# Decoder layer on one core: the first norm's scaling moved to GpSimd, GpSimd's order of a pass rotated, router steps of two batches in one operation each

## The chip, the cores and the metric

The kernel runs on one core of a Trainium2 chip. A core has five engines that work side by side, each through its own list of instructions in order: TensorE (PE: matmuls and transposes), VectorE (DVE), ScalarE (ACT), GpSimd (POOL), and SyncE (SP, which here only starts transfers). They wait for each other through semaphores. Matmuls write to PSUM, eight banks of 128 x 512 floats; VectorE and ScalarE read PSUM and SBUF, GpSimd reads and writes SBUF alone. The metric is the device time of one launch in microseconds; less is better.

## The reference

64 batches of 128 tokens with 256 features go through self-attention, cross-attention with a context, and a mixture of experts, each followed by a layer norm. Cut to what matters here:

```
x  = layernorm(x + attn(x))          # 16 heads of 16, rope, causal softmax      -> x1
x  = layernorm(x + xattn(x, ctx))    # two attentions between x1 and ctx, a gate -> x2
out = layernorm(x + ffn(x))
  ffn: xn     = x2 / rms(x2) * norm_weight
       logits = xn @ router_weight.T + router_bias        # 16 experts
       probs  = softmax(logits)
       idx    = top_k(logits.T, n_tokens / 16)            # each expert picks its tokens
       y      = gelu(xn[idx] @ fc1 + b1) @ fc2 + b2, weighted by probs, scatter-added
```

layernorm(x) is (x - mean) / sqrt(var + 1e-5) over the 256 features. The function before it, attn, is q, k, v = x W + b, rope on q and k, softmax(q k^T / 4 + mask) v, and an output product.

## The kernel before, in words

The program has four parts one after another: `decoder_attention` (all up to x2, the router's logits and probabilities), `choose_tokens`, `run_experts` and `finish`. The change is in `decoder_attention` alone.

Tokens lie on the 128 partitions. The 64 batches are taken in 32 pairs (G = 2, j = 0 and 1 within a pair). The work is a software pipeline written out by hand: `body(i)` of each engine is pass i, for i = -2 to 34, and passes 4 to 29 are a hardware loop. In pass i the engines make the scores and the softmax of pair i in eight steps s = 0 to 7 (four steps for each batch, four heads each), and beside them, spread over the steps, the projection and rope of pair i + 1, the end of self-attention and the cross features of pair i - 1, cross-attention and gate of pair i - 2, and the router of pair i - 3. Each engine runs its list in order, so the place of a call in `body` sets when it can run. Products are made in three passes over a high and a low part of each operand, so most tiles are split: a cast gives the high part and a subtraction the low one.

Names that the steps touch, in the order of a pass (lines of the kernel before):

- VectorE `qk_out` (L1143) adds the bias to the projection and writes `qkb`. GpSimd `rope_products_of` (L462, L463) and `rope_sums` (L474, L475) make `roped` of it. TensorE `transpose_qk` (L610) transposes `roped` in s = 2 (j = 0) and s = 5 (j = 1); ScalarE (L956) and VectorE (L1158) write the two parts of `qkT`, and SyncE stacks them for the scores.
- VectorE `norm1_stats` (L1205, L1207, L1211) adds the residual (`pre1`) and makes mean and variance (`mv1`). GpSimd `norm1_root` (L504, L506) makes 1/sqrt(var + eps), as a sum and a power. VectorE `norm1` (L1221) makes `x1` = (`pre1` - mean) * root, for j = 0 in s = 1 and for j = 1 in s = 4.
- TensorE `transpose_x1` (L698) transposes `x1` of the pair in s = 5, ScalarE (L980, L983) and VectorE `x1T_low` (L1227) write the two parts of `x1T`. Right behind the transposes TensorE's `features(i - 1, 1)` (through L568, out<-in `bank<-cT,wx`) multiplies the context `cT`.
- GpSimd `split_context` (L450, L452) splits the context that SyncE loaded (L390) into the two parts of `cT`. `split_x` (L439, L441) does so for x. `gate_ends` (L485, L486) makes `diff` and `base` for the gate; VectorE's `gate_and_stats` (L1296 and behind) reads them in s = 5 and 6. `keep_x1` (L495), `norm2_roots` (L517 to L527) and `add_bias` (L535) follow.
- TensorE `transpose_xn` (L838) opens the router in s = 0. Its bank 5 is shared with the projections, so it waits for `qkb`. `router` and `router_T` (L848, L862) follow; VectorE `router_maximum` (L1331, L1333) makes logits and their maximum, ScalarE `router_exponentials` the exponentials, VectorE `router_probs` (L1340, L1342, L1343) the probabilities, each once for every batch of the pair.
- `hold_pool` (L278) and `hold_dve` (L274) are tiny operations on a one-element tile that stand between a wait and the step that follows it.

## Time and profile before

| | us |
|---|---|
| median of 3 runs | 1819.66 |
| lowest and highest | 1816.43 and 1822.83 |
| the profiled execution | 1816.95 |
| its span, first to last instruction | 1814.9 |
| busy in the span: TensorE | 1554.8 (86%) |
| VectorE | 1416.1 (78%) |
| ScalarE | 956.0 (53%) |
| GpSimd | 1072.0 (59%) |

How to read it: the busy share is the time in which the engine had an instruction under way. The attention part takes the first 1186 us or so; its steady passes, where the loop repeats, last a little under 35 us each. The clock that TensorE was granted is 1.00 of full speed (2.4 GHz) there. In a timeline a number in brackets behind a row is the time that the engine sat idle before it, and what released it. Starts of successive matmul groups overlap the end of the group before, so distances are best taken from start to start.

### The profile page before, as it was taken

Reading aid. Unit: us, or ns where it says so; the run is one execution under the profiler, and the core shown is the slowest. Engines: PE = TensorE matmul, PEld = TensorE weight load, DVE = VectorE, ACT = ScalarE, POOL = GpSimd, SP = SyncE. Lnnn points to the kernel's source line nnn. Section 1 sums busy time; section 2 is a strip of 40 time slices with the busy share of each in tenths; the row PEclk is TensorE's granted clock in tenths of the full one; section 3 lists DMA queues with packets and bytes.
Section 4 is the critical chain, followed back from the end, with each engine's and each line's share of the span. In section 5 each row is a group of like instructions: output and inputs, shape, how many; then the busy total and the mean of one; then the engine's idle time right before and its main releaser. Section 6 shows DMA issues by size and latency. Waiting matters only on the chain. (4 is left out here: it accounts for less than half of the span.)

```text
span 1814.9 us, 42582 instructions
## 1 busy us (share of the span) xinstructions
PE 1554.8 (86%) x12826; PEld 1390.8 (77%) x12826; DVE 1416.1 (78%) x3454; ACT 956.0 (53%) x2609; POOL 1072.0 (59%) x1467
## 2 busy tenths in 40 slices
PE   5899999999999999999999999634469989999950
PEld 4888988888888888888888888533458878778840
DVE  4578888888888888888888887568758777877835
ACT  2567666666665766666666666300334434433417
POOL 4556656756666665675666663300078888888733
PEclk8899999999999999999999999978779999999975
DMA  5334443443433334343343342010045444454428
GB/s 183 115 103 114 118 120 108 117 120 95 129 114 104 119 117 113 108 117 123 95 131 112 100 119 73 31 31 0 7 158 136 124 133 120 115 139 112 111 45 349
DMA packets 152994, 203.22 MB, mean 112 GB/s; under 512 B 27937, under 2 KB 130209, under 8 KB 147185
## 3 DMA queue, kind: packets, MB, share of 16 engines
q1 hardware_dynamic: 136880, 176.88, 31.3%
q0 software_dynamic: 14336, 17.35, 5.6%
q10 hardware_dynamic: 1728, 8.39, 1.1%
q8 instruction: 24, 0.39, 0.1%
q14 instruction: 26, 0.21, 0.0%
HBM read 134.28 MB, written 68.26 MB: 112 GB/s over the span
## 5 line engine op out<-in xcount | busy, mean ns | idle before, releaser
L937 ACT ACTIVATE probs_a<-bank,nmax 128x128 f32<-128x128 f32 x1024 | 297.7, 400 | 14.4 <-DVE nmax L1167 11.5
L1932 PE MATMUL cbank<-xeT,w 128*128 128x512 f32 x768 | 194.7, 411 | 33.4 <-ACT h_full L1986 27.9
L1986 ACT ACTIVATE h_full<-cbank,b 128x512 f32<-128x512 f32 x128 | 88.0, 688 | 236.3 <-PE cbank L1932 176.7
L1932 PEld LDWEIGHTS cbank<-xeT,w 128*128 128x128 f32 x768 | 148.6, 197 | 74.6 <-ACT h_full L1986 34.5
L1949 PE MATMUL cbank<-w,h 128*128 128x256 f32 x1536 | 183.0, 279 | 0.6 <-DVE h L2030 0.6
L1949 PEld LDWEIGHTS cbank<-w,h 128*128 128x128 f32 x1536 | 179.8, 188 | 1.9 <-DVE h L2030 1.0
L1167 DVE TENSOR_REDUCE nmax<-bank 128x4 f32<-128x512 f32 x256 | 174.6, 682 | 7.3 <-PE bank L626 5.8
L641 PE MATMUL bank<-ident,probs_a 128*128 128x128 f32 x1024 | 154.5, 274 | 0.8 <-ACT probs_T L947 0.7
L626 PE MATMUL bank<-kstack,qstack 128*128 128x256 f32 x512 | 151.2, 377 | 0.0
L641 PEld LDWEIGHTS bank<-ident,probs_a 128*128 128x128 f32 x1024 | 123.0, 142 | 13.6 <-ACT probs_T L947 1.2
L1884 POOL DMA_INDIRECT x_rows<-y,scatter_rows x64 | 106.7, 1667 | 18.2 <-issue 18.2
L2028 DVE CAST h<-h_full 128x512 fp32r<-128x512 f32 x128 | 88.9, 694 | 36.3 <-ACT h_full L1986 35.8
L568 PE MATMUL bank<-wqk,xT 128*128 128x512 f32 x384 | 106.0, 413 | 12.0 <-DVE wv L1135 9.8
L278 POOL TENSOR_TENSOR pool_pad<-eps_col 1x1 f32<-1x1 f32 x128 | 29.5, 231 | 133.8 <-DMA cT_raw<-in_cT 133.4
L626 PEld LDWEIGHTS bank<-kstack,qstack 128*128 128x128 f32 x512 | 98.2, 192 | 9.7
L568 PE MATMUL bank<-wg,mixedT 128*128 128x256 f32 x768 | 103.7, 283 | 2.3 <-DVE mixedT L1279 2.3
L568 PEld LDWEIGHTS bank<-wg,mixedT 128*128 128x128 f32 x768 | 95.7, 188 | 3.6 <-DVE mixedT L1279 3.1
L622 PE MATMUL bank<-mask,ident_bf 128*128 128x512 bf16 x256 | 97.8, 382 | 0.4 <-DMA kstack<-qk_halves 0.3
L462 POOL TENSOR_TENSOR by_cos<-qkb,rope_cos 128x512 f32<-128x512 f32 x64 | 81.5, 1274 | 25.6 <-DVE qkb L1143 25.6
L504 POOL TENSOR_TENSOR rstd<-mv,eps_col 128x1 f32<-128x1 f32 x64 | 12.2, 191 | 137.8 <-DVE mv L1211 137.8
L2030 DVE TENSOR_TENSOR h<-h_full,h 128x512 fp32r<-128x512 f32 x128 | 88.9, 694 | 4.4
L1176 DVE COPY probs_T<-bank 128x512 f32<-128x512 f32 x128 | 87.0, 680 | 5.2 <-PE bank L641 5.2
(258 smaller groups left out, 4431.4 us busy)
## 6 DMA issues: line engine op xcount, KB each, us to landing
qk_halves<-qkT SPq DMA_DIRECT2D x64, 512.0 KB, 2.8
w_raw<-in_w SPq DMA_DIRECT2D x32, 1024.0 KB
qstack<-qk_halves SPq DMA_DIRECT2D x192, 128.0 KB, 2.9
kstack<-qk_halves SPq DMA_DIRECT2D x384, 64.0 KB, 2.9
normed_rows<-row SPq DMA_DIRECT2D x64, 136.0 KB, 1.9
xT_raw<-in_xT SPq DMA_DIRECT2D x64, 128.0 KB, 2.4
xb<-in_x SPq DMA_DIRECT2D x32, 256.0 KB, 2.7
cT_raw<-in_cT SPq DMA_DIRECT2D x32, 256.0 KB, 3.3
```

Of the source, the lines that this page charges most:

```text
L568: last = pe.matmul(out, stationary(a, c), moving(b, c), start=(k == 0 and c == 0), stop=(k == len(PASSES) - 1 and c == chunks - 1))
L622: pe.matmul(bank[t % 2][:], ident_bf[:], mask[:].rearrange("p h k -> p (h k)"), start=True, stop=False)
L626: last = pe.matmul(bank[t % 2][:, k * 2 * T:(k + 1) * 2 * T], qstack[:, j, tile, :], kstack[:, j, :, tile, :], start=False, stop=(k == 1))
L641: last = pe.transpose(bank[2][:, h * T:(h + 1) * T], probs_a[:, t, h], ident[:])
L937: last = act.activation(probs_a[:, t, h], bank[t % 2][:, h * T:(h + 1) * T], ACT.Exp, bias=nmax[:, UNITS * j + t, h:h + 1])
L1167: dve.tensor_reduce(out=nmax[:, UNITS * j + t], in_=bank[t % 2][:].rearrange("p (h k) -> p h k", h=HU), axis=AX_X, op=ALU.max, negate=True ...
L1884: pool.indirect_dma_start(sum_all, bass.IndirectOffsetOnAxis(ap=scatter_rows[:, k, q:q + 1], axis=0), y[:, k, q], None, compute_op=ALU.add ...
L1932: last = pe.matmul(bank[m % 2][:], w1[:, k, a, c, m * P:(m + 1) * P], xeT[:, b, c, :], start=(s == 0 and c == 0), stop=(s == 2 and c == DC ...
L1949: last = pe.matmul(bank[5 + q % 2][:, 0:D], h[:, k, a, m, q * P:(q + 1) * P], w2[:, k, b, m, :], start=(s == 0 and m == 0), stop=(s == 2 a ...
L1986: act.activation(h_full[:, m % 2], bank[m % 2][:], ACT.Gelu, bias=b1[:, k, m:m + 1]).then_inc(gelu_ready, 1)
L2028: dve.tensor_copy(h[:, k, 0, m], h_full[:, m % 2]).then_inc(h_high, 1)
L2030: dve.tensor_tensor(h[:, k, 1, m], h_full[:, m % 2], h[:, k, 0, m].bitcast(F32), ALU.subtract).then_inc(h_ready, 1)
```

## The change

Three things change, all inside `decoder_attention`. The first norm's scaling (`norm1`, one tensor_scalar for each batch) leaves VectorE and becomes the last step of GpSimd's `norm1_root`, behind a `hold_pool`. GpSimd's pass is written in another order: rope of j = 0 and the split of x come first, then both roots with their scalings, the rope of j = 1, and only then the context split and `gate_ends` of j = 0. VectorE's statistics of j = 0 stand one step later (s = 1, where `norm1` of j = 0 stood). And the router's bias, maximum, reciprocal and both products are done for both batches in one operation each, with the counts of the semaphores adapted.

```diff
             def norm1_root(g, j):
...
-                pool.tensor_tensor(rstd1[:, j], rstd1[:, j], minus_half[:], ALU.pow).then_inc(rstd1_ready, 1)
+                pool.tensor_tensor(rstd1[:, j], rstd1[:, j], minus_half[:], ALU.pow).then_inc(rstd1_made, 1)
+                need(pool, kept, g)
+                need(pool, x1T_done, g)
+                need(pool, rstd1_made, n + 1)
+                hold_pool(pool, 1 + j)
+                pool.tensor_scalar(x1[:, j], pre1[:, j], mv1[:, j, 0:1], rstd1[:, j], ALU.subtract, ALU.mult).then_inc(x1_ready, 1)
...
-                norm1_root(i - 1, 0)
                 rope_products_of(i + 1, 0)
                 rope_sums(i + 1, 0)
                 split_x(i + 1, 1)
-                split_context(i - 1)
-                gate_ends(i - 2, 0)
+                norm1_root(i - 1, 0)
                 norm1_root(i - 1, 1)
                 rope_products_of(i + 1, 1)
                 rope_sums(i + 1, 1)
+                split_context(i - 1)
+                gate_ends(i - 2, 0)
                 gate_ends(i - 2, 1)
...
             def norm1_stats(g, j):
...
-                need(dve, rstd1_ready, n - 1)
+                need(dve, x1_ready, n - 1)
                 need(dve, stats1, n + 1)
                 hold_dve(dve)
                 dve.bn_aggr(mv1[:, j], stats[:, 0]).then_inc(var1_ready, 1)
-
-            def norm1(g, j):
...
-                dve.tensor_scalar(x1[:, j], pre1[:, j], mv1[:, j, 0:1], rstd1[:, j], ALU.subtract, ALU.mult).then_inc(x1_ready, 1)
...
-            def router_maximum(g, j):
+            def router_maximum(g):
...
-                dve.tensor_tensor(lg[:, j], bank[5][:, D + j * E:D + (j + 1) * E], br[:], ALU.add).then_inc(lg_step, 1)
-                need(dve, lg_step, n + 1)
-                dve.tensor_reduce(out=lmax[:, j], in_=lg[:, j], axis=AX_X, op=ALU.max, negate=True).then_inc(lmax_ready, 1)
+                dve.tensor_tensor(lg[:], bank[5][:, D:D + G * E].rearrange("p (j e) -> p j e", j=G), br[:].unsqueeze(1).to_broadcast(both),
+                                  ALU.add).then_inc(lg_step, 1)
+                need(dve, lg_step, g + 1)
+                dve.tensor_reduce(out=lmax[:], in_=lg[:], axis=AX_X, op=ALU.max, negate=True).then_inc(lmax_ready, 1)
...
-                dve.tensor_scalar(row[:, j, D:ROW], lexp[:, j], lrec[:, j], None, ALU.mult)
-                dve.tensor_scalar(probs[:, bass.ts(n, 1), :].rearrange("p o e -> p (o e)"), lexp[:, j], lrec[:, j], None, ALU.mult).then_inc(row_ready, 1)
...
+                dve.tensor_tensor(row[:, :, D:ROW], lexp[:], lrec[:].to_broadcast(both), ALU.mult)
+                dve.tensor_tensor(probs[:, bass.ts(g, G), :], lexp[:], lrec[:].to_broadcast(both), ALU.mult).then_inc(row_ready, 1)
...
                     if s == 0:
                         values_out(i - 2, 1, 0)
-                        norm1_stats(i - 1, 0)
                         cross_maxima(i - 2, 0)
                     if s == 1:
                         normalise_heads(i - 1, 1)
                         cross_maxima(i - 2, 1)
-                        norm1(i - 1, 0)
+                        norm1_stats(i - 1, 0)
...
-                        norm1(i - 1, 1)
```

The order of instructions, first GpSimd at the start of a pass. Before (`rstd` is the root, `xT` and `cT` the split x and context):

```order
L504 TENSOR_TENSOR rstd<-mv,eps_col 128x1
L506 TENSOR_TENSOR rstd<-rstd,minus_half 128x1
L462 TENSOR_TENSOR by_cos<-qkb,rope_cos 128x512
L463 TENSOR_TENSOR by_sin<-qkb,rope_sin 128x512
L474 TENSOR_TENSOR roped<-by_cos,by_sin 128x32x8
L475 TENSOR_TENSOR roped<-by_sin,by_cos 128x32x8
L278 TENSOR_TENSOR pool_pad<-eps_col 1x1
L439 CAST xT<-xT_raw 128x2x128
L441 TENSOR_TENSOR xT<-xT_raw,xT 128x2x128
L278 TENSOR_TENSOR pool_pad<-eps_col 1x1
L450 CAST cT<-cT_raw 128x512
L452 TENSOR_TENSOR cT<-cT_raw,cT 128x512
```

and in the changed kernel:

```order
L462 TENSOR_TENSOR by_cos<-qkb,rope_cos 128x512
L463 TENSOR_TENSOR by_sin<-qkb,rope_sin 128x512
L474 TENSOR_TENSOR roped<-by_cos,by_sin 128x32x8
L475 TENSOR_TENSOR roped<-by_sin,by_cos 128x32x8
L278 TENSOR_TENSOR pool_pad<-eps_col 1x1
L439 CAST xT<-xT_raw 128x2x128
L441 TENSOR_TENSOR xT<-xT_raw,xT 128x2x128
L504 TENSOR_TENSOR rstd<-mv,eps_col 128x1
L506 TENSOR_TENSOR rstd<-rstd,minus_half 128x1
L278 TENSOR_TENSOR pool_pad<-eps_col 1x1
L511 TENSOR_SCALAR x<-pre,mv,rstd 128x256
```

The rope of j = 0 is now the first work of the pass, and the root of j = 0 with its scaling (L511) comes after the split of x; the context's split is gone from here.

GpSimd in the middle of the pass, before:

```order
L450 CAST cT<-cT_raw 128x512
L452 TENSOR_TENSOR cT<-cT_raw,cT 128x512
L485 TENSOR_TENSOR diff<-shared 128x256
L486 TENSOR_TENSOR base<-x_kept,shared 128x256
L504 TENSOR_TENSOR rstd<-mv,eps_col 128x1
L506 TENSOR_TENSOR rstd<-rstd,minus_half 128x1
L462 TENSOR_TENSOR by_cos<-qkb,rope_cos 128x512
L463 TENSOR_TENSOR by_sin<-qkb,rope_sin 128x512
L474 TENSOR_TENSOR roped<-by_cos,by_sin 128x32x8
L475 TENSOR_TENSOR roped<-by_sin,by_cos 128x32x8
```

and in the changed kernel, from the root of j = 1 on:

```order
L504 TENSOR_TENSOR rstd<-mv,eps_col 128x1
L506 TENSOR_TENSOR rstd<-rstd,minus_half 128x1
L278 TENSOR_TENSOR pool_pad<-eps_col 1x1
L511 TENSOR_SCALAR x<-pre,mv,rstd 128x256
L462 TENSOR_TENSOR by_cos<-qkb,rope_cos 128x512
L463 TENSOR_TENSOR by_sin<-qkb,rope_sin 128x512
L474 TENSOR_TENSOR roped<-by_cos,by_sin 128x32x8
L475 TENSOR_TENSOR roped<-by_sin,by_cos 128x32x8
L278 TENSOR_TENSOR pool_pad<-eps_col 1x1
L450 CAST cT<-cT_raw 128x512
L452 TENSOR_TENSOR cT<-cT_raw,cT 128x512
```

The split of the context stood ahead of the root and the rope of j = 1, and stands now behind both; the differences for the gate, of both batches, follow it.

VectorE in steps s = 0 and 1, before (`mv` holds mean and variance, `xnmax` and `xbias` belong to cross-attention, `heads` to self-attention):

```order
L1205 TENSOR_TENSOR pre<-bank,xb 128x256
L1207 BN_STATS stats<-pre 128x6
L274 MEMSET dve_pad 1x1
L1211 BN_AGGR mv<-stats 128x2
L1258 TENSOR_REDUCE xnmax<-bank 128x2
L1264 TENSOR_SCALAR xbias<-xnmax,shared 128x1 x2
L1167 TENSOR_REDUCE nmax<-bank 128x4
L1186 RECIPROCAL rec<-bank 128x16
L1188 TENSOR_TENSOR heads<-bank,rec 128x256
L1258 TENSOR_REDUCE xnmax<-bank 128x2
L1264 TENSOR_SCALAR xbias<-xnmax,shared 128x1 x2
L1221 TENSOR_SCALAR x<-pre,mv,rstd 128x256
```

and in the changed kernel:

```order
L1172 TENSOR_REDUCE nmax<-bank 128x4
L1191 RECIPROCAL rec<-bank 128x16
L1193 TENSOR_TENSOR heads<-bank,rec 128x256
L1253 TENSOR_REDUCE xnmax<-bank 128x2
L1259 TENSOR_SCALAR xbias<-xnmax,shared 128x1 x2
L1210 TENSOR_TENSOR pre<-bank,xb 128x256
L1212 BN_STATS stats<-pre 128x6
L274 MEMSET dve_pad 1x1
L1216 BN_AGGR mv<-stats 128x2
L1156 TENSOR_TENSOR v_aug<-bank,bqkv 128x16x16
L1326 TENSOR_TENSOR lg<-bank,br 128x32
L1329 TENSOR_REDUCE lmax<-lg 128x2
```

The statistics (`pre`, `stats`, `mv`) went behind the second cross maximum, to the place of the scaling `x<-pre,mv,rstd`.

## Rows read from the trace of the kernel before

**Rows 1.** Busy us by engine (x instructions), granted TensorE clock; one steady pass.

```profile
700.00:734.60 34.60, 33.66 (x302) 30.47 (x301) 29.87 (x76) 22.71 (x74) 21.71 (x35) 1.00 0.40 115
```

**Rows 2.** Waits of TensorE, 400 to 1100 us: total us, times, longest.

```profile
PE bank L838 <- DVE qkb L1143: 10.6, 20, 0.6
PE bank L610 <- POOL roped L475: 8.0, 20, 0.5
```

**Rows 3.** Timeline of TensorE: start us, length us, line, out<-in, count, idle before.

```profile
686.62 0.65 PE L838 MATMUL bank<-ident,row 128*128 128x128 f32 x4 [0.61 <-DVE qkb L1143]
...
706.51 1.66 PE L568 MATMUL bank<-cT,wx 128*128 128x256 f32 x12
...
719.86 0.99 PE L568 MATMUL bank<-wxv,x1T 128*128 128x258 f32 x6
721.43 0.65 PE L838 MATMUL bank<-ident,row 128*128 128x128 f32 x4 [0.59 <-DVE qkb L1143]
...
728.26 0.44 PE L795 MATMUL bank<-ident,xprobs 128*128 128x128 f32 x2
728.53 0.38 PE L676 MATMUL bank<-ident,heads 128*128 128x128 f32 x2
729.26 0.63 PE L610 MATMUL bank<-ident,roped 128*128 128x128 f32 x4 [0.35 <-POOL roped L475]
```

**Rows 4.** Timeline of TensorE where nothing interrupts it.

```profile
711.43 0.44 PE L676 MATMUL bank<-ident,heads 128*128 128x128 f32 x2
711.63 0.97 PE L568 MATMUL bank<-wxv,cT 128*128 128x258 f32 x6
712.43 1.60 PE L568 MATMUL bank<-x1T,wx 128*128 128x256 f32 x12
```

**Rows 5.** Timeline of ScalarE, from cross copy to the copy of `qkT`.

```profile
728.79 0.38 ACT L1024 ACTIVATE xprobs_T<-bank 128x256 f32<-128x256 f32 x1 [2.78 <-PE bank L795]
...
731.02 0.65 ACT L956 ACTIVATE qkT<-bank 128x512 fp32r<-128x512 f32 x1
```

**Rows 6.** Timeline of VectorE in one pass.

```profile
708.69 0.89 DVE L1227 TENSOR_TENSOR x1T<-x1T_raw,x1T 128x512 fp32r<-128x512 f32 x1 [0.86 <-ACT x1T L983]
...
720.61 0.68 DVE L1143 TENSOR_TENSOR qkb<-bank,bqkv 128x512 f32<-128x512 f32 x1
...
731.70 0.69 DVE L1158 TENSOR_TENSOR qkT<-bank,qkT 128x512 fp32r<-128x512 f32 x1 [0.76 <-ACT qkT L956]
...
733.91 0.18 DVE L1211 BATCH_NORM_AGGREGATE mv<-stats 128x2 f32<-128x6 f32 x1
```

**Rows 7.** Timeline of GpSimd in one pass.

```profile
734.60 0.18 POOL L278 TENSOR_TENSOR pool_pad<-eps_col 1x1 f32<-1x1 f32 x1 [4.21 <-DMA cT_raw<-in_cT]
...
735.41 1.28 POOL L452 TENSOR_TENSOR cT<-cT_raw,cT 128x512 fp32r<-128x512 f32 x1
...
738.07 0.19 POOL L504 TENSOR_TENSOR rstd<-mv,eps_col 128x1 f32<-128x1 f32 x1
...
738.87 1.27 POOL L462 TENSOR_TENSOR by_cos<-qkb,rope_cos 128x512 f32<-128x512 f32 x1
...
742.88 0.74 POOL L485 TENSOR_TENSOR diff<-shared 128x256 f32<-128x256 f32 x1
```

**Rows 8.** Groups of GpSimd by shape, whole program: busy us, mean ns.

```profile
L441 POOL TENSOR_TENSOR xT<-xT_raw,xT 128x256 fp32r<-128x256 f32 x64 | 48.4, 756 | 5.1
...
L506 POOL TENSOR_TENSOR rstd<-rstd,minus_half 128x1 f32<-128x1 f32 x64 | 35.8, 559 | 5.0
...
L439 POOL CAST xT<-xT_raw 128x256 fp32r<-128x256 f32 x64 | 24.7, 387 | 0.0
```

**Rows 9.** Group of VectorE by shape, 400 to 1100 us.

```profile
L1221 DVE TENSOR_SCALAR x<-pre,mv,rstd 128x256 f32<-128x256 f32 x40 | 36.5, 912 | 1.2
```

**Rows 10.** Timeline of TensorE, pass 1.

```profile
71.57 0.63 PE L610 MATMUL bank<-ident,roped 128*128 128x128 f32 x4 [2.31 <-POOL roped L475]
...
81.34 1.11 PE L698 MATMUL bank<-ident,x 128*128 128x128 f32 x4 [2.27 <-DVE x L1221]
```

More of the change, by code:

```diff
@@ L110, in decoder_attention @@
         eps_col = sb("eps_col", [P, 1])
-        pool_pad = sb("pool_pad", [1, 1])
+        pool_pad = sb("pool_pad", [1, 1 + G])
         dve_pad = sb("dve_pad", [1, 1])
@@ L216, in decoder_attention @@
         pool1 = sem("pool1")
-        rstd1_ready = sem("rstd1_ready")
+        rstd1_made = sem("rstd1_made")
         x1_ready = sem("x1_ready")
@@ L274, in hold_dve, with hold_pool @@
             dve.memset(dve_pad[:], 0.0)
-        def hold_pool(pool):
-            pool.tensor_tensor(pool_pad[:], eps_col[0:1, :], eps_col[0:1, :], ALU.add)
+        def hold_pool(pool, place=0):
+            pool.tensor_tensor(pool_pad[:, place:place + 1], eps_col[0:1, :], eps_col[0:1, :], ALU.add)
         block = ctx.enter_context(nc.Block())
@@ L396, in body @@
                         n = G * (i - 3) + j
-                        need(sp, row_ready, n + 1)
+                        need(sp, row_ready, i - 2)
                         sp.dma_start(rows_dram[:, bass.ts(n, 1), :], row[:, j:j + 1, :]).then_inc(row_stored[j], 16)
@@ L602, in transpose_qk @@
                     need(pe, v_ready, G * g)
-                    need(pe, lg_step, G * (g - 3))
+                    need(pe, lg_step, g - 3)
                 else:
@@ L853, in router_T @@
                     return
-                need(pe, lg_step, G * (g + 1))
+                need(pe, lg_step, g + 1)
                 if exists(g + 4):
@@ L1066, in router_exponentials @@
                 n = G * g + j
-                need(act, row_ready, n - 1)
-                need(act, lmax_ready, n + 1)
+                need(act, row_ready, g)
+                need(act, lmax_ready, g + 1)
                 act.activation(lexp[:, j], lg[:, j], ACT.Exp, bias=lmax[:, j], accum_out=lsum[:, j]).then_inc(lexp_ready, 1)
@@ L1211, in norm1_stats @@
                 dve.bn_aggr(mv1[:, j], stats[:, 0]).then_inc(var1_ready, 1)
-            def norm1(g, j):
-                if not exists(g):
-                    return
-                n = G * g + j
-                need(dve, kept, g)
-                need(dve, x1T_done, g)
-                need(dve, rstd1_ready, n + 1)
-                dve.tensor_scalar(x1[:, j], pre1[:, j], mv1[:, j, 0:1], rstd1[:, j], ALU.subtract, ALU.mult).then_inc(x1_ready, 1)
             def x1T_low(g):
@@ L1322, in rms_norm, with router_probs @@
                 dve.scalar_tensor_tensor(row[:, j, 0:D], x2[:, j], rrms2[:, j], nw[:], ALU.mult, ALU.mult).then_inc(xn_ready, 1)
[L1324 removed]
+            def router_maximum(g):
                 if not exists(g):
                     return
[L1327 to L1328 removed]
+                both = [P, G, E]
+                need(dve, lexp_ready, G * g)
                 need(dve, lgT_done, g)
                 need(dve, lg_done, G * (g + 1))
[L1331 to L1335 removed]
+                dve.tensor_tensor(lg[:], bank[5][:, D:D + G * E].rearrange("p (j e) -> p j e", j=G), br[:].unsqueeze(1).to_broadcast(both),
+                                  ALU.add).then_inc(lg_step, 1)
+                need(dve, lg_step, g + 1)
+                dve.tensor_reduce(out=lmax[:], in_=lg[:], axis=AX_X, op=ALU.max, negate=True).then_inc(lmax_ready, 1)
+            def router_probs(g):
                 if not exists(g):
                     return
[L1338 to L1343 removed]
+                both = [P, G, E]
+                need(dve, lexp_ready, G * (g + 1))
+                dve.reciprocal(lrec[:], lsum[:]).then_inc(lrec_ready, 1)
+                need(dve, lrec_ready, g + 1)
+                dve.tensor_tensor(row[:, :, D:ROW], lexp[:], lrec[:].to_broadcast(both), ALU.mult)
+                dve.tensor_tensor(probs[:, bass.ts(g, G), :], lexp[:], lrec[:].to_broadcast(both), ALU.mult).then_inc(row_ready, 1)
             def body(i):
@@ L1351, in body @@
                         v_out(i, 1)
-                        for j in range(G):
-                            router_maximum(i - 3, j)
+                        router_maximum(i - 3)
                     if s == 3:
@@ L1378, in body @@
                     if s == 4:
-                        for j in range(G):
-                            router_probs(i - 3, j)
+                        router_probs(i - 3)
                         v_out(i + 1, 0)
-                        norm1(i - 1, 1)
                         gate_out(i - 2, 0)
```

7 lines of the change are left out of this document (removed).

## The prediction

> **What bounds the kernel now.** I read the busy times by stretch first. In one steady pass of the attention loop (34.6 us, two batches) TensorE is busy 33.66 us, VectorE 29.87, ScalarE 22.71, GpSimd 21.71, at a granted clock of 1.00 [rows 1]. The reader should see that TensorE has under 1 us of idle time a pass, so nothing done to another engine can give more than that idle time unless it was setting it. Then who TensorE waited for: over 700 us (20 passes) it waited for two things only, 10.6 us for VectorE's `qkb` before the transposes of `row` (L838), and 8.0 us for GpSimd's `roped` before the transposes of L610 [rows 2]. Call them gap 1 (s = 0) and gap 2 (s = 2). Last the timelines of one pass, to see what each gap is hung on [rows 3 to 7].
>
> The idle time understates a gap, since matmuls overlap. Undisturbed, the six matmuls after L676 start 0.20 us after it and the next group 0.80 us after those (711.43, 711.63, 712.43) [rows 4]. With gap 1 the distance is 721.43 - 719.86 = 1.57, so it costs 0.77; with gap 2 it is 729.26 - 728.53 = 0.73, so it costs 0.53 [rows 3]. The transposes right after a gap seem slower too (0.65 and 0.63 for four); I add 0.05 and 0.03 for that, an estimate, and take 0.82 and 0.56. Gap 1 averages 10.6/20 = 0.53 idle, 0.06 less than in this pass, so both together are worth about 1.32 us a pass.
>
> **Gap 2 goes: -0.56.** `rope_products` of j = 0 stood behind `norm1_root`, which waited for VectorE's statistics. It now opens GpSimd's pass. `qkb` ends at 720.61 + 0.68 = 721.29 [rows 6]; rope takes 742.88 - 738.87 = 4.01 [rows 7]; `roped` is there at 725.3, and TensorE wants it at 728.53 + 0.20 = 728.73. The first norm's statistics of j = 0 (a sum, bn_stats and bn_aggr) move one step later on VectorE, ahead of `v_out` and the router's maximum, for which L610 also waits; the norm that leaves and the router maximum that is halved pay for them. I cost that at nothing. If it were late, gap 2 would only be kept, and as shown next that changes nothing in the sum.
>
> **A new wait: TensorE for the context, +0.70 + X.** This is the step I see against the change. `split_context` made `cT` early, between the two ropes. Now it comes after both roots, both norm steps and the second rope, and the first product of `features(i-1, 1)` (L568, cT) needs it in s = 5. The chain, in this pass:
> - ScalarE's copy L1024 follows TensorE's L795 at 728.26; from there ScalarE works without a gap up to `qkT` at 731.02 [rows 5]. VectorE waits for that (0.76), does `qkT` at 731.70 and has the statistics of j = 1 at 733.91 + 0.18 = 734.09 [rows 6]. This hangs on L795, not on L610, so the end of gap 2 doesn't make it earlier.
> - GpSimd starts the root about 0.1 later, 734.19. Root: 738.87 - 738.07 = 0.80, plus 0.24 for the pad and its wait (estimate; the pad alone is 0.18) [rows 7]. The norm step then starts at 735.23 and takes X, of which 0.05 overlaps what follows.
> - Second rope 4.0 (its 4.01 a little less, with fewer VectorE steps beside it), context from pad to end 735.41 + 1.28 - 734.60 = 2.09 [rows 7], TensorE's start 0.14 after the release (721.29 to 721.43). Sum: 735.23 - 0.05 + 4.0 + 2.09 + 0.14 = 741.41 + X.
> - TensorE comes to the product at 706.51 + 34.81 (the pass from 686.62 to 721.43) = 741.32, less 0.56 for gap 2 = 740.76 [rows 3]. Stall: 0.65 + X, and 0.05 for slower matmuls behind it: 0.70 + X.
>
> The transfer of `cT` itself is no part of it: `split_x` of j = 1, for which its queue waits, is earlier than before, and the copy landed by 734.60 already [rows 7].
>
> **Gap 1 goes too: -0.76 on average.** It is set by VectorE's stretch that begins when ScalarE hands over `x1T` (708.69, after a wait of 0.86) and ends with `qkb` [rows 6]. That start follows TensorE's transposes of s = 4 and 5, which stand ahead of the new stall, so VectorE's stretch stays put while TensorE is pushed back by 0.14 + X. Whatever the change saves on VectorE before 708.69 (two norm steps of 912 ns on average [rows 9], which is long for 256 elements, four small router products made two, two small operations less in the maximum) only lengthens that 0.86 us wait: cost and gain nothing. VectorE's limit is gap 2's 0.56 earlier than now, hence no pass can gain more than about 0.55.
>
> **X, one tensor_scalar of 128x256 on GpSimd.** The trace before has none. From below: its cast of 128x256, one tensor in, 387 ns. From above: its tensor_tensor of that shape, two tensors in, 756 ns [rows 8]; farther, a two-input step of twice the size, 1.27 us [rows 7]. It reads one tensor and two numbers per partition, so I go with the cast plus 0.1: X = 0.49.
>
> The rows put one tensor in at 387 ns and two at 756. The Trainium skill (GPSIMD Engine Reference, section 3.1) has a rule for this: a body of at most two operations runs at 1.03 cycles per element, which with a fixed part as in the cast's row would be an estimate of about 0.4 us, the cast's own time. By the rule the sum would be 2.6 us lower than by my X.
>
> **Sum.** A pass changes by 0.70 + X - 1.32 = X - 0.62; with X = 0.49 by -0.13. All three parts exist in passes 2 to 30, 29 of them: -3.8 us. In pass 1 TensorE waited 2.31 us for `roped` and 2.27 us for x1, whose root stood behind the context [rows 10]. Both go; the product behind them, which began at about 82.1 (81.34 and most of the transposes' 1.11), now waits for the context. L610 starts 2.55 earlier, at 69.02; in the steady pass the context is ready 741.41 + X - 728.73 = 12.7 + X after that, here about 1.6 less (estimate: ScalarE has no cross-attention work yet): 80.6, so -1.5 us, between 0 and -4. The drain after pass 30 swaps a few tenths either way (context later by 0.3, router chain shorter by 0.3): 0. Total -5.3 us. The profiled execution took 1816.95 us (span 1814.9), so its like would take 1811.6. It lies 2.7 under the median of the three timed runs, 1819.66; from that median I get 1814.
>
> **Rivals.**
> - A, the new stall is smaller than I work out, as each of eight terms may be 0.1 off, or X is at the cast's 0.39. Then gap 1 becomes the limit: at best 29 x -0.55 - 1.6 = -17.6, 1802 us. For it: the chain has estimates only at the GpSimd links. Against: rope and context are 6.1 us of rows that repeat in every pass.
> - B, slower: the norm step on GpSimd is dear, and stands in the chain that TensorE now waits for. The price is 29 us per us of X. With X = 1.27, as two passes over the tile would take, 29 x 0.65 - 0.8 = +18, 1838 us. If the step is held up by one VectorE step of 0.69 (the `qkb` of j = 1, which falls there), X is 1.18 and the time 29 x 0.56 - 0.8 = +15.4, 1835 us. It decides from X = 0.85, where the sum passes +5.4; from X = 0.9 the differences of j = 0, which now come after the context, would be late for VectorE as well. For it: a one-element power takes GpSimd 559 ns, more than the whole cast [rows 8], so its operations aren't all alike; and the same norm step on VectorE takes 912 ns with GpSimd at work beside it [rows 9]. Against: cast and subtraction have steady times, and the VectorE steps around 735 read PSUM. For the holding up the Trainium skill has a rule (SBUF — State Buffer, "Who interferes with whom"): the two engines share a port pair, and whoever comes second is blocked for the whole instruction, but only by a VectorE step in a two-port mode or with two SBUF inputs. By that rule the 912 ns are blocked time, which agrees with the row, and the new place is free.
> - C, the order does nothing that can be measured: with X = 0.75 the old gaps and the new one cancel (29 x 0.13 - 1.3 = +2.5, 1822 us). Against: it needs the dearer row.
>
> **How the numbers follow.** What a measurement of this kernel can tell from no change is 0.3%, 5.5 us. Forecast (X between 0.4 and 0.6, the chain as worked out, 1811 to 1818) 0.42, A 0.18, C 0.22, B 0.18. The forecast's middle lies at the bound itself, so I split it, 0.28 faster and 0.14 the same. Faster: 0.28 + 0.18 = 0.46. Same: 0.14 + 0.22 = 0.36. Slower 0.18. The range takes in A, C and half of B: 1802 to 1830.
>
> **What would show it.** In the changed profile: no TensorE wait for `roped` at L610, no wait for `qkb` at L838, and a new one of 1.1 us a pass at the first product with cT, released by GpSimd's subtraction L452. The norm step on GpSimd near 0.5 us. VectorE some 3 us a pass less busy, its wait for `x1T` from 0.86 to over 2 us. TensorE's pass 34.65 against 34.8 us. The prediction is wrong if L838 still waits (then the stall is shorter than I say), if the statistics of j = 1 come at another time after L795 than 5.8 us, or if VectorE waits for `base`.

## The result and the profile after

The changed kernel takes 1836.17 us, median of 10 runs (1830.73 to 1847.31). The kernel before takes 1820.53 us in the 10 runs beside it. The ratio is 1.0093, with a 95% interval of 1.0072 to 1.0113. I had predicted 1814 us, and had given "slower" a chance of 0.18; the time lies above my range (1802 to 1830).

One steady pass of the changed kernel, in the columns of [rows 1]:

```profile
700.00:735.40 35.40, 34.08 (x310) 30.62 (x302) 29.19 (x69) 22.58 (x73) 24.58 (x40) 1.00 0.38 112
```

The pass is about 35.4 us long where it was 34.8, at the same clock of 1.00. TensorE's busy time is little more than the 33.66 us of [rows 1], GpSimd's rose from 21.71 to 24.58. The waits between 400 and 1100 us, as in [rows 2] (us in total, times, longest):

```profile
DVE headsT L1200 <- ACT headsT L977: 23.2, 20, 1.2
PE bank L573 <- POOL cT L452: 22.2, 19, 1.2
DVE nmax L1172 <- PE bank L631: 16.0, 19, 0.9
PEld bank L819 <- ACT shared L1042: 7.9, 20, 0.4
```

Lines of TensorE, ScalarE and VectorE have moved by 5: L573 was L568, L615 was L610, L843 was L838. Both waits of [rows 2] are gone, and one for the context (`cT`) took their place, 1.17 us a pass. GpSimd's timeline of the part that leads to it, against [rows 7]:

```profile
706.01 0.19 POOL L504 TENSOR_TENSOR rstd<-mv,eps_col 128x1 f32<-128x1 f32 x1 [3.51 <-DVE mv L1216]
706.27 0.57 POOL L506 TENSOR_TENSOR rstd<-rstd,minus_half 128x1 f32<-128x1 f32 x1
707.02 0.18 POOL L278 TENSOR_TENSOR pool_pad<-eps_col 1x1 f32<-1x1 f32 x1 [0.17 <-POOL rstd L506]
707.19 1.22 POOL L511 TENSOR_SCALAR x<-pre,mv,rstd 128x256 f32<-128x256 f32 x1
708.38 1.26 POOL L462 TENSOR_TENSOR by_cos<-qkb,rope_cos 128x512 f32<-128x512 f32 x1
...
712.47 0.60 POOL L450 CAST cT<-cT_raw 128x512 fp32r<-128x512 f32 x1
713.15 1.27 POOL L452 TENSOR_TENSOR cT<-cT_raw,cT 128x512 fp32r<-128x512 f32 x1
```

The scaling step L511, my X, took 1.22 us; over all 64 it is 1213 ns at least, 1214 median, 1241 at most. Every other link is within 0.14 us of what I worked out; the largest miss is the root with its pad, 707.19 - 706.01 = 1.18 us against 1.04. On TensorE the chain's two ends are:

```profile
700.08 0.44 PE L800 MATMUL bank<-ident,xprobs 128*128 128x128 f32 x2
714.55 1.67 PE L573 MATMUL bank<-cT,wx 128*128 128x256 f32 x12 [1.16 <-POOL cT L452]
```

That is 14.47 us from one to the other. My chain, with the measured X put in, gives 741.41 + 1.21 - 728.26 = 14.36. And my formula X - 0.62 would have given +0.59 a pass, where +0.58 was measured.

The pass can be cut at these two starts. From the cross transposes (L795, now L800) to the product with `cT` it is 13.08 us before and 14.47 in the changed kernel; from there to the next cross transposes 21.72 and 20.88 (means of ten passes). The first part grew by 1.39, where 0.14 + X with the measured X gives 1.35. The second fell by 0.84, which is gap 1, forecast at 0.76. So the sum fits this kernel once X is right. It doesn't show that each of its steps is right, for the chain to the context hides what happens beside it. The next rows, of VectorE in the same pass, show what I had taken for a constant:

```profile
715.33 1.03 DVE L1222 TENSOR_TENSOR x1T<-x1T_raw,x1T 128x512 fp32r<-128x512 f32 x1 [0.87 <-ACT x1T L988]
716.28 0.96 DVE L1291 SCALAR_TENSOR_TENSOR diff<-gate_z,diff 128x256 f32<-128x256 f32 x1
717.27 0.84 DVE L1294 SCALAR_TENSOR_TENSOR pre<-diff,base 128x256 f32<-128x256 f32 x1
721.48 0.42 DVE L1291 SCALAR_TENSOR_TENSOR diff<-gate_z,diff 128x256 f32<-128x256 f32 x1
727.55 0.68 DVE L1148 TENSOR_TENSOR qkb<-bank,bqkv 128x512 f32<-128x512 f32 x1
```

The same operation diff takes 0.96 us here and 0.42 us 5 us later. The kernel before has this too; here are a gate step of GpSimd and two diffs of VectorE:

```profile
708.98 1.19 POOL L486 TENSOR_TENSOR base<-x_kept,shared 128x256 f32<-128x256 f32 x1
709.50 0.95 DVE L1296 SCALAR_TENSOR_TENSOR diff<-gate_z,diff 128x256 f32<-128x256 f32 x1
714.48 0.41 DVE L1296 SCALAR_TENSOR_TENSOR diff<-gate_z,diff 128x256 f32<-128x256 f32 x1
```

The stretch from x1T to `qkb`, on which gap 1 hangs, is longer than before (12.23 us against 11.91, below), though the change touches none of its instructions.

### The profile page after: what moved, and what is told of

The parts are those of the page before. It is cut to its first block and busy times, and to the rows that moved or that the text cites. A ratio compares the mean times of both kernels' runs of the same rounds, so it can differ in the third digit from the quotient of the medians.

```text
span 1842.1 us, 42377 instructions
## 1 busy us (share of the span) xinstructions
PE 1569.5 (85%) x12826; PEld 1397.4 (76%) x12826; DVE 1382.6 (75%) x3230; ACT 945.6 (51%) x2609; POOL 1162.5 (63%) x1595
## 5 line engine op out<-in xcount | busy, mean ns | idle before, releaser
L631 PE MATMUL bank<-kstack,qstack 128*128 128x256 f32 x512 | 150.7, 376 | 0.0
L573 PE MATMUL bank<-wqk,xT 128*128 128x512 f32 x384 | 105.0, 409 | 12.2 <-DVE wv L1140 10.0
L631 PEld LDWEIGHTS bank<-kstack,qstack 128*128 128x128 f32 x512 | 98.1, 192 | 9.7
L573 PE MATMUL bank<-wg,mixedT 128*128 128x256 f32 x768 | 102.5, 282 | 2.3 <-DVE mixedT L1274 2.3
L573 PEld LDWEIGHTS bank<-wg,mixedT 128*128 128x128 f32 x768 | 95.8, 188 | 3.1 <-DVE mixedT L1274 3.1
L1008 ACT ACTIVATE shared<-bank,folded_bias 128x256 f32<-128x256 f32 x128 | 53.7, 470 | 83.3 <-PE bank L573 83.3
L573 PE MATMUL bank<-cT,wx 128*128 128x256 f32 x384 | 55.0, 294 | 39.7 <-POOL cT L452 39.7
```

Source lines behind the costliest of these rows:

```text
L573: last = pe.matmul(out, stationary(a, c), moving(b, c), start=(k == 0 and c == 0), stop=(k == len(PASSES) - 1 and c == chunks - 1))
L631: last = pe.matmul(bank[t % 2][:, k * 2 * T:(k + 1) * 2 * T], qstack[:, j, tile, :], kstack[:, j, :, tile, :], start=False, stop=(k == 1))
```

## The experiments

The ratios are against runs of the kernel before on the same chip. "Stretch" is VectorE's time from the start of x1T to the start of the next `qkb` of j = 0; "rest" is from there to the next x1T. Both are means over some 10 passes between 600 and 960 us, worked out from starts in VectorE's timeline. "x1T, diff, pre" are the mean durations of the three VectorE steps that open the stretch. The pass is stretch plus rest.

| kernel | ratio (95%) | pass | stretch | rest | x1T, diff, pre |
|---|---|---|---|---|---|
| before | 1 | 34.78 | 11.91 | 22.88 | 0.88, 0.95, 0.63 |
| changed | 1.0093 (1.0072 to 1.0113) | 35.36 | 12.23 | 23.12 | 1.04, 0.96, 0.84 |
| e1 | 1.0073 (1.0044 to 1.0103) | 35.25 | 12.33 | 22.92 | 1.29, 0.74, 0.84 |
| e2 | 1.0080 (1.0051 to 1.0108) | 35.38 | 12.16 | 23.22 | 0.89, 0.95, 0.84 |
| e3 | 1.0008 (0.9987 to 1.0029) | 34.77 | 11.86 | 22.91 | 0.79, 0.96, 0.63 |
| e4 | 1.0455 (1.0425 to 1.0486) | 37.57 | 13.52 | 24.05 | 1.04, 0.95, 0.84 |
| e5 | 0.9932 (0.9905 to 0.9959) | 34.39 | 11.52 | 22.87 | 1.12, 0.52, 0.42 |
| f1 | 1.0002 (0.9975 to 1.0029) | 34.79 | 11.91 | 22.88 | 0.88, 0.95, 0.63 |
| f2 | 1.0045 (1.0016 to 1.0074) | 35.13 | 12.15 | 22.99 | 0.98, 0.90, 0.81 |
| g1 | 0.9975 (0.9944 to 1.0007) | 34.95 | 12.05 | 22.90 | 1.13, 0.96, 0.49 |
| g2 | 0.9836 (0.9791 to 0.9880) | 34.01 | 11.13 | 22.88 | 0.70, 0.42, 0.43 |
| g3 | 0.9965 (0.9934 to 0.9997) | 34.83 | 11.93 | 22.88 | 0.90, 0.93, 0.65 |
| g4 | 1.0053 (1.0024 to 1.0082) | 35.24 | 12.33 | 22.91 | 1.06, 0.94, 0.84 |
| g5 | 0.9895 (0.9836 to 0.9953) | 34.40 | 11.11 | 23.28 | 0.69, 0.42, 0.42 |
| g6 | 1.0068 (1.0031 to 1.0106) | 35.25 | 11.95 | 23.28 | 0.92, 0.74, 0.84 |

**First round: is it the chain to the context?** Theory: X is dear and its chain stalls TensorE. Each of the four changes one link of that chain.

e1 puts the scaling back on VectorE; e2 moves the context up between the roots; e3 replaces the scaling by a copy (it leaves out the normalising); e4 adds a spare step to the chain:

```diff
 e1 (in VectorE's steps s = 2 and s = 4; taken out of norm1_root)
+                        norm1(i - 1, 0)
+                        norm1(i - 1, 1)
 e2
                 norm1_root(i - 1, 0)
+                split_context(i - 1)
                 norm1_root(i - 1, 1)
 e3
-                pool.tensor_scalar(x1[:, j], pre1[:, j], mv1[:, j, 0:1], rstd1[:, j], ALU.subtract, ALU.mult)
+                pool.tensor_copy(x1[:, j], pre1[:, j])
 e4
+                if j == 1:
+                    pool.tensor_tensor(scratch[:], nw[:], bg[:], ALU.add)
```

> The changed kernel with one part undone: the first norm's scaling is back on VectorE (s = 2 for j = 0, s = 4 for j = 1); rotation, late context split and joined router steps stay. Chain theory (TensorE waits for the context, and the context stands behind a norm step of 1.21 us on GpSimd): the chain is 1.45 us shorter (step and pad), the 1.16 us idle at the first product with cT is gone or under 0.1, and the pass falls from 35.36 to 34.2 to 34.5 us, where VectorE's qkb is the limit again: 1803 to 1811 us, 9 to 17 under the kernel before. Port theory (GpSimd's added work blocks VectorE, which is then late): faster than the changed kernel as well, but the wait at cT stays about as it is. If neither holds: near 1836.

> The changed kernel with split_context between the two roots instead of behind the second rope; the scaling stays on GpSimd. Chain theory: cT is ready 5 us or more before TensorE wants it, no wait at the first product with cT, x1 of j = 1 is still 2 us early; pass 34.2 to 34.5 us, 1803 to 1811 us in all. Port theory: GpSimd does the same work, so VectorE is blocked as before and most of the loss stays, 1828 to 1838.

> The changed kernel with GpSimd's tensor_scalar replaced by a plain copy of the same tile (x1 is then not normalised: that part is left out). The copy should take 0.39 us. Chain theory: the pass is shorter by the 0.82 us that the step is shorter, 34.54 us, so 29 passes give 24 us: 1812 us, 8 under the kernel before. It tests the forecast's sum at a value of X near the one it took. Port theory: as with the chain only if the blocked VectorE steps (the router's row product of 1.85 us) shrink too; they should not, since the ropes beside them stay.

> The changed kernel with one more GpSimd step of 0.73 us (a tensor_tensor of 128x256 on a scratch tile) ahead of the scaling of j = 1, so that the chain is 0.68 us longer. Chain theory: each of 29 passes is longer by 0.68, +20 us against the changed kernel, 1856 us, and the idle time at the first product with cT is 1.8 us. Port theory: GpSimd is 69% busy and this adds 2%: under +4 us.

Measured: e1 1831.76, e2 1832.44, e3 1819.18, e4 1899.63 us, before 1816.39. The chain theory missed all four times; the port theory's range held in e2 alone. e3 is the telling one for the forecast. With the 0.39 us of the copy for X and nothing else changed, the loss against the kernel before is gone (ratio 1.0008 where the changed kernel has 1.0093). But X - 0.62 gives -0.23 a pass there, and the pass stayed at 34.77 against 34.78: the gain did not come. TensorE's wait for the context is small in e3:

```profile
PE bank L573 <- POOL cT L452: 4.7, 20, 0.3
```

In e1 and e2 no idle time for `cT` was left but 0.3 us once (in e1 that product still started 0.27 us late), and yet the pass stayed at 35.3; a wait for `qkb` was there again (14.1 and 14.5 us in 20 passes, more than the 10.6 of [rows 2]). So cutting the chain wins next to nothing: another limit lies right beneath it. In e4, a spare step of 0.73 us in the chain cost 2.2 us a pass: the product with `cT` came 0.69 us later, and the part behind it took 22.40 us instead of 20.88. The granted clock shows where the rest went; the columns are those of [rows 1], in windows of 1 us:

```profile
716.00:717.00 1.00, 0.00 (x0) 0.00 (x0) 0.63 (x2) 1.00 (x4) 1.00 (x1) 1.00 0.57 196
717.00:718.00 1.00, 0.62 (x4) 0.63 (x5) 0.00 (x0) 0.97 (x2) 1.00 (x3) 0.89 0.65 144
718.00:719.00 1.00, 1.00 (x7) 1.00 (x6) 0.87 (x1) 0.10 (x1) 1.00 (x2) 0.50 0.57 201
719.00:720.00 1.00, 1.00 (x7) 1.00 (x6) 1.00 (x2) 0.00 (x0) 1.00 (x2) 0.50 0.00 0
720.00:721.00 1.00, 1.00 (x6) 1.00 (x6) 0.93 (x3) 0.84 (x2) 1.00 (x3) 0.50 0.00 0
721.00:722.00 1.00, 1.00 (x10) 1.00 (x9) 0.56 (x3) 0.00 (x0) 0.92 (x2) 0.90 0.00 0
```

TensorE stood idle for 1.82 us, and then its clock was 0.50 (1.2 GHz) for over 3 us: 7 matmuls a microsecond instead of 10. Behind the changed kernel's own idle time of 1.16 us the clock stays at 1.00:

```profile
714.00:715.00 1.00, 0.45 (x3) 0.46 (x4) 0.46 (x1) 0.97 (x3) 1.00 (x2) 1.00 0.73 173
715.00:716.00 1.00, 1.00 (x11) 1.00 (x10) 0.67 (x1) 0.30 (x1) 1.00 (x3) 1.00 0.64 221
```

**Second round: which part of the change?** e5 undoes e1's and e2's part together. f1 is the kernel before with the joined router steps alone. f2 is the kernel before with these moves alone:

```diff
 f2, GpSimd's order
-                norm1_root(i - 1, 0)
                 rope_products_of(i + 1, 0)
                 rope_sums(i + 1, 0)
+                norm1_root(i - 1, 0)
                 split_x(i + 1, 1)
 f2, VectorE: norm1_stats(i - 1, 0) from s = 0 to s = 1, norm1(i - 1, 0) from s = 1 to s = 2
```

> The changed kernel with two parts undone together: the scaling of the first norm is back on VectorE and the context is split between the two roots. Left of the change: rope ahead of the roots, both gate_ends together at the end, joined router steps. Theory P (GpSimd's four gate_ends steps, now in a row, lie beside VectorE's x1T, diff and pre and lengthen them): nothing waits for the context any more, but the wait for qkb stays near 0.7 us a pass; pass 35.1, time 1825 (1821 to 1830). Theory K (what made e1 slow was the 0.27 us that its first product with cT still waited): pass 34.95, time 1822. Theory L (gap 2 is given back by ScalarE and all the rest was the late context): pass 34.8, time 1816.

> The kernel before with one part of the change alone: the router's maximum and its probabilities of both batches in one operation each (VectorE's row product becomes a tensor_tensor of 128x32 with two inputs). Theory P or L: VectorE has spare time before x1T, so nothing moves: pass 34.8, time 1816 within 3. Theory J (the joined product, 1.85 us in the changed kernel beside GpSimd's rope against 0.23 to 0.78 us for each of the four small ones, makes x1T late): qkb 0.3 to 0.5 us later, pass 35.1 to 35.3, time 1825 to 1830.

> The kernel before with one part alone: rope of j = 0 opens GpSimd's pass, ahead of the root, and the statistics and the scaling of j = 0 come one step later on VectorE. Context and gate_ends stay where they were. My prediction's step: gap 2 goes, worth 0.56 us a pass, with no new wait for the context: pass 34.3, time 1800. Theory L (in e1 to e4 the 0.56 was lost again within the next step, where TensorE waits for ScalarE's shared): pass 34.75 to 34.8, time 1814 to 1817. Theory R (the later statistics make VectorE late): over 1822.

Measured: e5 1806.9, f1 1819.38, f2 1826.83 us, before 1819.71. f1 did nothing, as theories P and L had it. e5 was faster than all three theories had it. f2 was slower, though gap 2 was closed in it; that is theory R's time, but not its mechanism, for VectorE still waits 0.89 us a pass for `x1T`, so it isn't late there. The table gives the reason: the rest is 22.9 us in before, e1, e3, e5 and f1 alike, with gap 2 and without; what differs is the stretch. Here is e5, GpSimd first and then VectorE:

```profile
726.15 0.73 POOL L486 TENSOR_TENSOR base<-x_kept,shared 128x256 f32<-128x256 f32 x1
727.45 0.74 POOL L441 TENSOR_TENSOR xT<-xT_raw,xT 128x256 fp32r<-128x256 f32 x1
728.14 0.18 POOL L278 TENSOR_TENSOR pool_pad<-eps_col 1x1 f32<-1x1 f32 x1
728.27 0.60 POOL L495 COPY x_kept<-x 128x512 f32<-128x512 f32 x1
```

```profile
728.20 1.22 DVE L1227 TENSOR_TENSOR x1T<-x1T_raw,x1T 128x512 fp32r<-128x512 f32 x1 [0.86 <-ACT x1T L983]
729.35 0.42 DVE L1296 SCALAR_TENSOR_TENSOR diff<-gate_z,diff 128x256 f32<-128x256 f32 x1
729.79 0.43 DVE L1299 SCALAR_TENSOR_TENSOR pre<-diff,base 128x256 f32<-128x256 f32 x1
```

GpSimd's four `gate_ends` steps are over at 726.9, before x1T starts, and diff and pre take 0.42 and 0.43. Only x1T is still long, and it lies beside GpSimd's pad and copy L495. In the kernel before diff took 0.95.

f3 is the kernel before with four spare steps in GpSimd's idle time, to price X's parts:

```diff
+                    pool.tensor_scalar(scratch[:, 0], nw[:], eps_col[:], None, ALU.subtract)
+                    pool.tensor_scalar(scratch[:, 1], nw[:], 0.5, 2.0, ALU.subtract, ALU.mult)
+                    pool.tensor_scalar(scratch[:, 2, :D // 2], nw[:, :D // 2], eps_col[:], minus_half[:], ALU.subtract, ALU.mult)
+                    pool.tensor_tensor(scratch[:, 2, D // 2:], nw[:, :D // 2], eps_col[:].to_broadcast([P, D // 2]), ALU.subtract)
```

> The kernel before with four GpSimd steps on a tile that nothing reads, put into GpSimd's idle time before the second norm's roots. They price the forms of tensor_scalar: (a) 128x256, one number per partition, one operation; (b) 128x256, two immediates, two operations; (c) 128x128, two numbers per partition, two operations; (d) a tensor_tensor of 128x128 with a broadcast column. If the dear part is the number of operations: (a) 0.65, (b) 1.2, (c) 0.65. If it is the number read per partition: (a) 0.8, (b) 0.4, (c) 0.65. If every tensor_scalar is dear: (a) and (b) 1.2. (d) 0.4 either way. The time should stay within 2 us of the kernel before.

The view by tile gives the number of times, then the shortest, median and longest duration in ns:

```profile
L556 POOL TENSOR_SCALAR scratch<-nw,eps_col x35: 915/917/934, 52.4 to 1188.6; 128x256 f32<-128x256 f32 x35
L557 POOL TENSOR_SCALAR scratch<-nw x35: 1063/1065/1810, 53.3 to 1189.5; 128x256 f32<-128x256 f32 x35
L558 POOL TENSOR_SCALAR scratch<-nw,eps_col,minus_half x35: 782/784/1063, 55.1 to 1190.6; 128x128 f32<-128x128 f32 x35
L559 POOL TENSOR_TENSOR scratch<-nw,eps_col x35: 389/391/482, 55.8 to 1191.4; 128x128 f32<-128x128 f32 x35
```

No single part is the dear one. One operation with one number per partition takes 0.92, two with immediates 1.07, two with two numbers 1.21. From 128 to 256 elements the last rises by 0.43, so some 0.35 is fixed. None of my three rules fits. I had also expected no effect on the time. The one run took 1847.52 us, which as a single run says little, but its pass is 35.26 and its stretch 12.38 with x1T, diff and pre as before. The 0.47 us lie in diff and pre of j = 1, which run alone in the kernel before (0.41 and 0.42) and here meet the spare steps:

```profile
718.90 0.78 POOL L558 TENSOR_SCALAR scratch<-nw,eps_col,minus_half 128x128 f32<-128x128 f32 x1
719.02 0.59 DVE L1302 SCALAR_TENSOR_TENSOR diff<-gate_z,diff 128x256 f32<-128x256 f32 x1
719.65 0.69 DVE L1305 SCALAR_TENSOR_TENSOR pre<-diff,base 128x256 f32<-128x256 f32 x1
```

"Idle" GpSimd time was not free either.

**Third round: the meeting of GpSimd and VectorE.** All four start from a kernel above. g1 is e5 with one spare step ahead of `gate_ends`; g2 is e5 with the copy moved; g3 is f1 with `gate_ends(i - 2, 0)` behind the second rope, so with gap 2; g4 is the changed kernel with the context ahead of the second rope:

```diff
 g1
+                if j == 0:
+                    pool.tensor_tensor(scratch[:], nw[:], bg[:], ALU.add)
                 pool.tensor_tensor(diff[:, j], mixed[:, j, 0], mixed[:, j, 1], ALU.subtract)
 g2
-                keep_x1(i - 1)
                 norm2_roots(i - 2)
+                keep_x1(i - 1)
 g4
                 norm1_root(i - 1, 1)
+                split_context(i - 1)
                 rope_products_of(i + 1, 1)
                 rope_sums(i + 1, 1)
-                split_context(i - 1)
```

> e5 (scaling on VectorE, context between the roots; pass 34.38, 1807 us) with one spare GpSimd tensor_tensor of 128x256 (0.73 us, on a tile nobody reads) ahead of its four gate_ends steps. Nobody waits for GpSimd there. Theory P (VectorE's x1T, diff and pre are held up by whichever GpSimd step they meet; the pass is VectorE's stretch from x1T to qkb plus a constant 22.9 us): the gate steps end at x1T plus diff instead of before them, the stretch grows from 11.5 to 12.1 us, pass 35.0, time 1824 (1819 to 1828). Theory C (only the chain to the context counts): nothing waits, pass 34.4, time 1807.

> e5 with GpSimd's copy of x1 (COPY 128x512, 0.60 us) moved behind the second norm's roots. In e5 it starts 0.07 us after VectorE's x1T does, and x1T takes 1.22 us instead of 0.69. Theory P: x1T runs alone in 0.69, the stretch falls from 11.5 to 11.0, pass 33.9 if TensorE (busy 34.05 of 34.38 us there) can follow, else 34.2: time 1793 to 1802. Theory C: no change, 1807.

> The kernel with the joined router steps alone (f1: pass 34.73, 1819 us) with one step moved: gate_ends of j = 0 behind the second rope, as in e5. The root still stands ahead of the first rope, so TensorE still waits 0.4 us a pass for roped (gap 2). Theory L (gap 2 costs nothing, since ScalarE takes its gain back within the next step): GpSimd's gate steps lie against VectorE as in e5, pass 34.4, time 1808 (1804 to 1811). Theory M (gap 2 counts): pass 34.9, time 1822. If the four gate steps meet x1T, diff and pre after all, the durations of these three show it, and the pass is 22.9 plus the stretch.

> The changed kernel with split_context ahead of the second rope instead of behind it: the context is there 4.0 us earlier, the scaling stays on GpSimd, the second rope comes 2.1 us later, and all that GpSimd does after it stays where it was. Theory C (the late context is all that costs): the wait for cT goes, pass 34.6 or less, time 1812 or less. Theory P with C (the late context sets 35.36, and right behind it, at 35.1 to 35.2, stands VectorE's stretch held up by the gate steps): the wait for cT goes, the wait for qkb comes, pass 35.1 to 35.3, time 1829 to 1833.

Measured: g1 1819.94, g2 1795.87, g3 1818.64, g4 1832.36 us, before 1822.51. g1 (pass 34.95) and g2 (34.01) came out as theory P said: a spare 0.73 us on an engine that nobody waits for cost 0.56 us a pass, and moving a copy out of the way gained 0.38. g2's two engines:

```profile
719.21 0.74 POOL L486 TENSOR_TENSOR base<-x_kept,shared 128x256 f32<-128x256 f32 x1
720.50 0.73 POOL L441 TENSOR_TENSOR xT<-xT_raw,xT 128x256 fp32r<-128x256 f32 x1
730.69 0.60 POOL L495 COPY x_kept<-x 128x512 f32<-128x512 f32 x1
```

```profile
721.25 0.69 DVE L1227 TENSOR_TENSOR x1T<-x1T_raw,x1T 128x512 fp32r<-128x512 f32 x1 [0.86 <-ACT x1T L983]
721.86 0.42 DVE L1296 SCALAR_TENSOR_TENSOR diff<-gate_z,diff 128x256 f32<-128x256 f32 x1
722.32 0.43 DVE L1299 SCALAR_TENSOR_TENSOR pre<-diff,base 128x256 f32<-128x256 f32 x1
```

L441 ends at 721.23 and x1T starts at 721.25: all three steps run alone. g3's gate steps met VectorE's after all (diff 0.93), so it followed "22.9 plus the stretch" and not the time of either theory, and tells nothing of gap 2 by itself. g4 is the telling one for the change, and came out as "P with C" said. Its context is in time, nobody waits for `cT`, and its pass is still 35.24. TensorE waits for this instead:

```profile
PE bank L843 <- DVE qkb L1148: 14.3, 20, 0.7
```

So two limits lie side by side. The chain to the context sets the changed kernel's pass, 35.36; with that wait gone VectorE's stretch sets 35.24, only 0.12 us less.

**Fourth round: what takes gap 2's gain back?** TensorE's timeline around L610, f1 with gap 2, then e5 without:

```profile
690.37 0.44 PE L795 MATMUL bank<-ident,xprobs 128*128 128x128 f32 x2
691.40 0.63 PE L610 MATMUL bank<-ident,roped 128*128 128x128 f32 x4 [0.38 <-POOL roped L475]
694.56 0.66 PE L814 MATMUL bank<-ident,shared 128*128 128x128 f32 x4
```

```profile
712.93 0.44 PE L795 MATMUL bank<-ident,xprobs 128*128 128x128 f32 x2
713.42 0.60 PE L610 MATMUL bank<-ident,roped 128*128 128x128 f32 x4
717.12 0.66 PE L814 MATMUL bank<-ident,shared 128*128 128x128 f32 x4
```

L610 starts 1.03 us after L795 with the gap and 0.49 without; L814 starts 4.19 us after it in both. L814 waits for ScalarE's L1037 (L1042 in the changed kernel), the last of a stretch without a pause that begins with the copy L1024 behind L795, ahead of L610. g5 is g2, and g6 is f1, each with L1037 put ahead of the copy of `qkT`:

```diff
+                        mixed_out(i - 2, 0)
                         qkT_out(i + 1, 0)
-                        mixed_out(i - 2, 0)
```

> The fastest version so far (g2: pass 34.01, 1796 us, gap 2 closed) with ScalarE's two copies L1037 (shared, two groups of 128x256, 0.90 us) put ahead of its copy of qkT (0.65 us) in the same step. Theory L (ScalarE gives gap 2's gain back: TensorE's transposes L814 start 4.19 us after L795 with and without the gap, because they wait for L1037): L1037 is ready 0.48 us earlier, L814 follows its predecessor by 0.3 instead of 0.53, and the rest of the pass (22.88 us from qkb to x1T in ten of thirteen kernels) falls to 22.6; pass 33.7 to 33.8, time 1787 to 1791. Theory T (22.88 us is set by TensorE's own work): no change, or qkT's delay makes it slower.

> The same swap of ScalarE's L1037 and its copy of qkT in the kernel with the joined router steps alone (f1: pass 34.79, 1819 us), where TensorE still waits 0.38 us for roped (gap 2). Theory L: here TensorE comes late to L814 by itself, ScalarE's copy is no limit, so nothing moves: pass 34.8, time 1816 to 1822. Theory N (the earlier L1037 helps for another reason than the closed gap): the same gain as in g5, pass 34.5.

Measured: g5 1803.31, g6 1830.55 us, before 1819.73. Both are slower than what they start from. For g5 only theory T had left that open, with a late `qkT` as the reason; for g6 no theory had it. The starts settle the question all the same (means from `qkb` of j = 0): L814 moved from 11.80 in g2 to 11.49 in g5, with the gap closed, and stayed where it was, 11.81 in f1 and 11.80 in g6, with the gap there. That is theory L. But the product behind it (L568 with `wqk`) moved from 12.21 to 12.63 in both, as it needs VectorE's low part of `qkT`, whose copy on ScalarE the swap put 0.72 us later. In g5:

```profile
PE bank L568 <- DVE qkT L1158: 10.8, 20, 0.5
```

So ScalarE bounds two neighbouring steps of TensorE by one stretch, and swapping the order inside it feeds one and starves the other.

## Why the prediction was wrong, point by point

- **X = 0.49: the step that failed, 1.21 measured.** This term of the sum was too small by 0.72 us. Over 29 passes that is 20.9 us, and 22.2 lie between the 1814 that I forecast and the 1836.17 measured. e3, with 0.39 in X's place, takes the loss away. X holds no waiting, since its longest is 1.24. The range I kept had 1.27 at its far end, and I leant to the cast's row because the step reads one tensor. The rule of the Trainium skill that I weighed there (GPSIMD Engine Reference, section 3.1) gave 0.4, and the trace says three times that: the measurement decides. f3 shows that the nearest row by what is read is not the nearest by time: every form of tensor_scalar lies above the tensor_tensor of the same shape (0.92 to 1.21 against [rows 8]'s 0.76).
- **The new wait for the context, 0.70 + X: right but for X.** The chain came within 0.11 us of its sum once X was known. The wait of 1.17 us a pass meets the forecast 1.1 only by luck: with the true X my sum says 0.65 + 1.21 = 1.86 idle, and TensorE came to the product some 0.56 later than I had it, as the next point shows.
- **Gap 2 goes, -0.56: the wait went, the gain didn't.** L610 follows L795 0.54 us sooner, as forecast. Its gain is back by L814, where TensorE meets ScalarE, and the product with `cT` stands 13.06 to 13.10 us behind L795 in kernels with gap 2 and in kernels without it, as long as the context is in time (13.08 before, 13.10 in f1, 13.09 in e5, 13.06 in e2). I had written of the statistics that they hang "on L795, not on L610"; the same holds for ScalarE's L1037, and I didn't ask which of TensorE's own next steps wait for that. This step failed as well. It cost the sum nothing here, since the chain to the context hangs on L795 too and gap 2 cancels out of X - 0.62. It did set my floor wrong: with VectorE's stretch as it was before, "no pass can gain more than about 0.55" should have been about nothing, and e3 gained nothing. (L610 waited in no kernel that has the rope first.)
- **Gap 1 goes, as "VectorE's stretch stays put": it went, by 0.84, but the reason is wrong.** The stretch is not a constant. It opens with x1T, diff and pre, which read two tensors each, and each one waits out the GpSimd step it meets: alone they take 0.69, 0.42, 0.42 (g2), in the changed kernel 1.04, 0.96, 0.84. The kernel before had shown it, with the 0.95 for diff at 709.50 beside GpSimd's gate step of 1.19 at 708.98, against 0.41 for its like at 714.48. The Trainium skill's rule on the shared ports (SBUF — State Buffer, "Who interferes with whom"), that a VectorE step with two SBUF inputs and a GpSimd step that reads SBUF contend for a port pair which one of them holds for its whole length, agrees with these rows. I used it to ask whether the scaling would be held up (it wasn't) and not to ask where the gate steps would land. In the changed kernel the longer stretch is hidden: 12.23 + 22.9 = 35.13 is under the 35.36 of the chain. It decides as soon as the chain is cut (e1, g4).
- **The saving on VectorE costs and gains nothing: right for the time** as far as the joined steps go (f1: 1.0002). The size was off: 29.19 us busy against 29.87, not 3 us less. The joined product of 128x32 took 1.85 us beside GpSimd's rope, in f1 0.22 to 0.60. Nor did the wait for x1T grow over 2 us; it stayed at 0.87, and the time went to waits further up (for L631, 0.8 us a pass; for L977, 1.2 where it was 0.5).
- **The sum.** 29 passes by 0.58 are 16.8 us, and the medians differ by 15.6. Rival B (X dear, 1835 to 1838, at 0.18) named the right time, and a dear X in the chain is what set it. Its two reasons for a dear X did not both hold: the step was never held up (1213 to 1241 ns over all 64), and whether it makes two passes over the tile no run shows. Nor did VectorE wait for the differences of j = 0, as B had it from X = 0.9.
- **The parts of the change.** From e5 (34.39), the later context alone gives 35.25 (e1), since it pushes the gate steps onto VectorE's three; the scaling on GpSimd alone gives 35.38 (e2), of which the stretch explains 0.64 and the rest 0.35; both together give 35.36. With both undone the rest of the change gains 0.7%, and with the copy out of the way (g2) 1.6%.

What stays open: why the rest is 23.2 in e2, where TensorE also waited 3.4 us in 14 passes for `gate_z`, I did not follow up. I also made no kernel with the scaling on GpSimd in which both the context is in time and the gate steps miss VectorE's, and none in which ScalarE's stretch from L1024 to L1037 is shorter as a whole, so what either would give is not known.
